# A decoder layer on eight cores: the written-out order of work on TensorE, ScalarE, VectorE and GpSimd is replaced by another order of the same steps

## The chip, the cores and the metric

The kernel runs on one Trainium2 chip, on all eight of its cores at once. Every core takes 4 of the 32 batches and works alone; nothing is exchanged between cores. The metric is the time on the device of the slowest core. Engines are named as the profile names them: PE is TensorE (PEld its weight loads), DVE is VectorE, ACT is ScalarE, POOL is GpSimd, SP is SyncE, which only starts transfers.

## What is computed

One decoder layer in float32 for x of shape (32, 128, 256), 16 heads of 16 columns, three sublayers, each on a layer norm and each added back to x:

```python
x = x + attn(_layernorm(x), Wq, Wk, Wv, Wo)                 # causal, 128 tokens, softmax over keys
x = x + xattn(_layernorm(x), ctx, mask, mask, fside, ...)   # q from x, k and v from ctx, biases,
                                                            # logits + fside (128 x 128 per batch)
x = x + ffn(_layernorm(x), w_gate, w_up, w_down)            # inner size 1024
# ffn: _bitlinear(silu(_bitlinear(x, w_gate)) * _bitlinear(x, w_up), w_down)
# _bitlinear: rows rounded to 8 bits by their own largest value,
#             weights rounded to -1, 0 or 1 by the mean size of the whole matrix
```

In the cross attention the values are computed from the projected keys. The rounding of the weights needs the mean of all their sizes first, then a rounding, then a clip.

## The kernel before, in words

**Units.** A core has 4 batches (B = 4), and each goes through a self attention and a cross attention. These are 8 units, numbered u = 0 to 7: units 0 to 3 are the self attentions of batches 0 to 3, units 4 to 7 their cross attentions. Then each batch b = 0 to 3 goes through the feed-forward part. The cross attention of batch b needs its self attention done; the feed-forward part of b needs unit b + 4.

**A unit's steps.** The 16 heads are worked in 4 groups of 4 heads (g), the scores in 2 pairs of groups. For a unit u:

- `plain_scores(u, pair)` (PE) writes queries x keys into banks 0 and 1; `row_max(u, g)` (DVE, L1142) takes each row's largest value from them, `split_max(u)` (DVE, L1149 and L1151) cuts the 16 values into two bf16 parts, `turn_max(u)` (PE, L503) turns them into bank 0 and `maxima(u)` (ACT, L827) copies them out. `plain_scores(u + 1, 0)` waits for that copy, because it writes bank 0 again.
- `turned_scores(u, pair)` (PE, L518 to L533) writes the scores again, with keys on the partitions and the largest values taken off, into banks 2 and 3; `leads(u, g)` and `fulls(u, g)` (ACT, L835 and L841) take the exponential twice, once as f16 and once as f32; `rests(u, g)` (POOL, L1555) is their difference; `weighted_values(u, g)` (PE, L554 to L556) multiplies both with the values.
- `normalise(u)` (DVE, L1156 to L1158) divides, once all four groups are there; `turn_y(u)` (PE, L565), `turned_y(u)` (ACT, L845) and `project(u)` (PE, L576) are the output projection; `residual(u)` (DVE, L1167 or L1170, then L1172 and L1174) adds it to x and takes mean and variance; `rsqrt(u)` (POOL, L1560 and L1562).
- Before a cross unit u + 4: `query_rows(u)` (DVE, L1178), `turn_query_rows(u)` (PE, L585), `cross_queries(u, weights)` (PE, L604; it also sums the weight sizes, L600), `query_leads(u)` and `query_rests(u)` (ACT, L858; DVE, L1187), `pick_queries(u)` (PE, L433: the queries are picked into stacks of 64 rows), `stacked_queries(u)` on ACT (L875) and on DVE (L1193). `add_output_bias(u)` (POOL, L1582) adds the output bias to x and waits for `query_rows(u)`.
- Before all of this stand the projections of the self attention, the picks of its stacks (`pick_self(b, which)` on PE, `picked_lead` on ACT, `picked_rest` on DVE), and the keys and values of the cross attention (`cross_key_columns`, `cross_value_pair` and, for the values' second parts, `cross_value_rows`, `cross_value_lead`, `cross_value_rest`).

**The feed-forward part.** For batch b: `ffn_rows(b)` (DVE, L1178), `ffn_range(b)` (DVE, L1205 to L1212), `ffn_round` or `round_rows` (DVE or ACT, L905), `turn_ffn_rows(b)` (PE, L624), `turned_ffn_rows(b)` (ACT, L880), and for two halves j `gate_up(b, j)` (PE, L644), `gate_tanh` (ACT, L889), `gate_product` (DVE, L1226), `up_copy` with `products` on POOL (L895, L1599) or `vector_products` on DVE (L1233), `half_range` (DVE, L1239); then `product_range` (DVE, L1250 to L1255), `round_products` (ACT, L901), `turn_c` (PE, L655), `turned_products` (ACT, L918), `down(b)` (PE, L668), and the last additions. The three weight matrices are made ternary beside the attention: `weight_size` (ACT, L865), `weight_scale` (DVE), `round_weight` (ACT, L871), `ternary_top` and `ternary_floor` (DVE, L1295 and L1300); gate_up(0, 0) needs those of gate and up, down(0) those of down.

**What sets the order.** Nothing is scheduled by a tool. Each engine has a function that calls the steps in the order in which they are written (from L669 on PE, L962 on ACT, L1391 on DVE, L1619 on POOL), and an engine runs its queue strictly in that order. A step starts with waits for semaphores, which count how many steps of another engine are done; a step whose wait is not met holds everything behind it on its engine:

```python
            def plain_scores(u, pair):

                if pair == 0:
                    wait(pe, mt_ready, u)
                    if is_cross(u):
                        pe.wait_ge(k2_in, H2 * SLOTS * 16)
                        pe.wait_ge(q2s_act, u - B + 1)
```

## Time and profile before

| | us |
|---|---|
| median of 3 runs (126.7 to 128.55) | 126.76 |
| the profiled execution | 127.2 |
| its span on the slowest core (core 7) | 125.4 |
| spans of the other cores | 122.9 to 124.5 |
| busy on that core: PE, PEld | 108.1, 78.7 |
| busy on that core: DVE, ACT, POOL | 95.4, 91.1, 70.9 |

The profiled execution lies 0.4 us above the median, and its span 1.8 us under its own time. No engine is busy throughout: the span is made of stages in which different engines are full, and of hand-overs between them. The chain that ended last is 48% PE, 20% DVE, 11% ACT, 7% issue (time in which an engine waited for nothing that the profile shows), 6% DMA and 3% POOL. A busy PE is not PE at its peak, as its matmuls overlap.

### The profile page before, as it was taken

How to read it: one execution, taken by the hardware profiler on the slowest of the kernel's cores; microseconds unless marked ns; L12 is line 12 of the kernel's file. 1: busy time of each engine (PE TensorE's matmuls, PEld its weight loads, DVE VectorE, ACT ScalarE, POOL GpSimd, SP SyncE). 2: the span in 40 equal slices, each digit the busy share in tenths (PEclk: the TensorE clock that was granted, in tenths of full speed). 3: DMA queues.
4: the chain of work that ended last, by engine and by line, in shares of the span. 5: the costliest groups of instructions: out<-in, count | busy, mean ns of one | idle time of the engine just before them, and what ended most of it. 6: DMA issues, size and time to landing. Idle time of an engine off the chain costs nothing.

```text
span 125.4 us, 3623 instructions; the slowest of 8 cores (122.9 to 125.4 us)
## 1 busy us (share of the span) xinstructions
PE 108.1 (86%) x1413; PEld 78.7 (63%) x1413; DVE 95.4 (76%) x251; ACT 91.1 (73%) x181; POOL 70.9 (57%) x83
## 2 busy tenths in 40 slices
PE   5989799998789977997999999999998849586771
PEld 1339698766779867785686758767666437252450
DVE  3366749999897784769379889899498896999951
ACT  4123665598798476899899997996995857697850
POOL 1066349176747572993876766357897844230820
PEclk9999999999999999999999999999999985999999
DMA  1999978000849999800000000000000000000012
GB/s 45 258 239 289 255 206 219 1 5 5 254 110 146 114 317 392 269 10 0 0 5 0 0 5 0 0 5 0 3 5 0 3 0 0 0 5 0 23 61 84
DMA packets 8752, 10.45 MB, mean 83 GB/s; under 512 B 1312, under 2 KB 7584, under 8 KB 8608
## 3 DMA queue, kind: packets, MB, share of 16 engines
q1 hardware_dynamic: 8592, 10.17, 30.2%
q8 instruction: 11, 0.18, 0.6%
q10 hardware_dynamic: 144, 0.07, 0.3%
q14 instruction: 5, 0.04, 0.2%
HBM read 9.18 MB, written 1.05 MB: 82 GB/s over the span
## 4 chain that ended last, share of the span: by engine, by line
PE 48%; DVE 20%; ACT 11%; issue 7%; DMA 6%; POOL 3%; SPq 2%; DVEq 0%; ACTq 0%
DMA w_raw<-in_wv 6%; PE bank L407 5%; DVE neg_max L1142 5%; PE bank L576 5%; PE bank L433 4%; PE bank L464 3%; PE bank L518 3%; PE bank L528 3%; PE bank L494 2%; PE bank L384 2%; PE bank L533 2%; ACT p_full L841 2%; PE bank L565 2%; PE bank L520 2%; PE bank L487 2%
## 5 line engine op out<-in xcount | busy, mean ns | idle before, releaser
L1555 POOL TENSOR_TENSOR p_lo<-p_full,p_hi 128x512 f16<-128x512 f32 x32 | 37.2, 1169 | 20.3 <-ACT p_full L841 20.3
L835 ACT ACTIVATE p_hi<-bank 128x512 f16<-128x512 f32 x32 | 19.3, 606 | 7.9 <-PE bank L533 7.7
L1142 DVE TENSOR_REDUCE neg_max<-bank 128x4 f32<-128x512 f32 x32 | 20.6, 681 | 4.8 <-PE bank L494 4.8
L841 ACT ACTIVATE p_full<-bank 128x512 f32<-128x512 f32 x32 | 19.5, 614 | 0.0
L1599 POOL TENSOR_TENSOR c<-c,gate 128x512 f32<-128x512 f32 x5 | 6.4, 1281 | 10.0 <-DVE gate L1226 8.7
L576 PE MATMUL bank<-wo,yt 128*128 128x256 f32 x32 | 9.7, 430 | 0.5 <-ACT yt L845 0.5
L359 PE MATMUL bank<-filler 128*128 128x512 bf16 x17 | 6.7, 572 | 1.5 <-DVE filler L1344 1.5
L518 PE MATMUL bank<-pos_hi,ident_r 128*128 128x512 f32 x16 | 7.5, 468 | 0.2
L464 PE MATMUL bank<-head_bits 64*128 64x256 bf16 x64 | 6.6, 273 | 1.1 <-ACT nm_t L827 0.7
L655 PE MATMUL bank<-ident,c 128*128 128x128 f32 x32 | 5.4, 300 | 2.3 <-ACT c L901 1.9
L1335 DVE CAST stack_self<-bank 128x512 f16<-128x512 f32 x8 | 5.5, 686 | 2.4 <-PE bank L433 2.3
L889 ACT ACTIVATE tanh<-bank,gate_scale 128x512 f32<-128x512 f32 x8 | 5.5, 689 | 2.4 <-issue 2.4
L576 PEld LDWEIGHTS bank<-wo,yt 128*128 128x128 f32 x32 | 5.9, 207 | 1.6 <-ACT yt L845 0.7
L655 PEld LDWEIGHTS bank<-ident,c 128*128 128x128 f32 x32 | 4.0, 155 | 4.0 <-ACT c L901 2.9
L528 PE MATMUL bank<-nm_t,head_bits 64*128 64x128 bf16 x128 | 6.3, 217 | 0.0
L1226 DVE SCALAR_TENSOR_TENSOR gate<-tanh,bank 128x512 f32<-128x512 f32 x8 | 5.3, 681 | 1.4 <-ACT tanh L889 1.3
L520 PE MATMUL bank<-pos_lo,ident_r 128*128 128x512 f32 x16 | 6.3, 394 | 0.0
L528 PEld LDWEIGHTS bank<-nm_t,head_bits 64*128 64x128 bf16 x128 | 4.4, 94 | 3.1 <-issue 2.9
L554 PE MATMUL bank<-v_self,p_hi 128*128 128x17 f16 x64 | 6.0, 172 | 0.2 <-ACT stack_self L940 0.2
L668 PE MATMUL bank<-t_down,cq_t 128*128 128x256 bf16 x32 | 4.6, 274 | 1.7 <-ACT cq_t L918 1.7
L554 PE MATMUL bank<-v_cross,p_hi 128*128 128x17 f16 x64 | 5.9, 172 | 0.1
L487 PE MATMUL bank<-pos_n,ident_r 128*128 128x512 f32 x16 | 5.9, 452 | 0.0
(188 smaller groups left out, 342.7 us busy)
## 6 DMA issues: line engine op xcount, KB each, us to landing
stack_cross<-parts_k SPq DMA_DIRECT2D x8, 128.0 KB, 4.9
w_raw<-in_gate SPq DMA_DIRECT2D x1, 1024.0 KB, 9.8
ffn_b<-in_up SPq DMA_DIRECT2D x1, 1024.0 KB, 12.0
ffn_c<-in_down SPq DMA_DIRECT2D x1, 1024.0 KB, 14.3
x<-in_x SPq DMA_DIRECT2D x2, 256.0 KB, 4.8
w_raw<-in_wk SPq DMA_DIRECT2D x2, 256.0 KB, 8.2
w_raw<-in_wv SPq DMA_DIRECT2D x2, 256.0 KB, 8.9
ctx_t<-in_ctx_t SPq DMA_DIRECT2D x1, 512.0 KB, 9.6
```

What stands on the lines that cost most here:

```text
L464: nc.tensor.matmul(over_heads_at(out, i * HALF_T), head_rows[rows, H8 + 2 * turned + i, :], over_heads(head_rows[rows, H8 + 4, turned * HA ...
L487: nc.tensor.matmul(out[:, :], ident_r[:, :], over_heads(pos_n[:, u % B, :]), start=True, stop=False, skip_group_check=True)
L518: nc.tensor.matmul(out[:, :], ident_r[:, :], over_heads(pos_hi[:, u % B, :]), start=True, stop=False, skip_group_check=True)
L520: nc.tensor.matmul(out[:, :], ident_r[:, :], over_heads(pos_lo[:, u % B, :]), start=False, stop=False, skip_group_check=True)
L528: nc.tensor.matmul(out[:, j * T:(j + 1) * T], head_rows[base:base + STACK, hd % H8, :], nm_t[u % 2][base:base + STACK, :], start=False, st ...
L554: nc.tensor.matmul(out, p_hi[:, hd, :], vh, start=True, stop=False)
L576: last = nc.tensor.matmul(w_bank[:, D:2 * D], yt[:, k, :], w[:, k, :], start=(k == 0), stop=(k == KT - 1))
L655: last = nc.tensor.transpose(second_banks(b)[half][:, j * T:(j + 1) * T], c[b % 2][:, col:col + P], ident[:, :])
L835: nc.scalar.activation(p_hi[:, first:first + HG, :], rows, ACT.Exp)
L841: nc.scalar.activation(p_full[g % 2][:, :, :], rows, ACT.Exp).then_inc(exp_done, 1)
L1142: nc.vector.tensor_reduce(neg_max[:, first:first + HG], s_bank[g % 2][:, :].rearrange("p (h t) -> p h t", t=T), AXX, ALU.max, negate=True) ...
L1555: nc.gpsimd.tensor_tensor(p_lo[:, first:first + HG, :], p_full[g % 2][:, :, :], p_hi[:, first:first + HG, :], ALU.subtract).then_inc(pl_do ...
```

## The change

The lists of calls are written in another order on all four engines. No step is added, removed or altered, and no wait, buffer, bank or transfer is changed: each list has the same calls as before (146 on PE, 169 on ACT, 151 on DVE, 67 on POOL). SP's queue is untouched. The diff is long; its core:

```diff
--- before.py
+++ after.py
 (PE, around units 2 to 5)
-            turn_y(1)
             plain_scores(3, 1)
             turned_scores(2, 1)
+            cross_queries(0, ())
             project(1)
-            cross_queries(0, ())
+            weighted_values(2, 0)
             turn_max(3)
-            weighted_values(2, 0)
-            turned_scores(3, 0)
             weighted_values(2, 1)
             pick_queries(0)
+            turned_scores(3, 0)
             weighted_values(2, 2)
             weighted_values(2, 3)
+            plain_scores(4, 0)
             turn_query_rows(1)
-            plain_scores(4, 0)
             turn_y(2)
             cross_queries(1, ())
-            project(2)
             plain_scores(4, 1)
             turned_scores(3, 1)
             pick_queries(1)
+            project(2)
+            turn_max(4)
             weighted_values(3, 0)
-            turn_max(4)
             weighted_values(3, 1)
-            turn_query_rows(2)
+            plain_scores(5, 0)
             turned_scores(4, 0)
-            plain_scores(5, 0)
             weighted_values(3, 2)
             weighted_values(3, 3)
+            turn_query_rows(2)
+            plain_scores(5, 1)
             cross_queries(2, (0, 1))
             turn_y(3)
-            plain_scores(5, 1)
             turned_scores(4, 1)
             project(3)
+            weighted_values(4, 0)
             turn_max(5)
-            weighted_values(4, 0)
+            pick_queries(2)
             weighted_values(4, 1)
-            pick_queries(2)
             turned_scores(5, 0)
...
 (ACT, around units 3 and 4)
-            picked_lead(3, 0)
+            fulls(1, 0)
             leads(1, 1)
-            fulls(1, 0)
             fulls(1, 1)
+            turned_y(0)
             picked_lead(3, 1)
             leads(1, 2)
+            fulls(1, 2)
             leads(1, 3)
-            fulls(1, 2)
-            turned_y(0)
             fulls(1, 3)
             maxima(2)
             leads(2, 0)
-            cross_value_lead(0)
+            leads(2, 1)
             fulls(2, 0)
-            leads(2, 1)
             fulls(2, 1)
             turned_query_rows(0)
             turned_y(1)
-            cross_value_lead(1)
+            cross_value_lead(0)
             leads(2, 2)
             fulls(2, 2)
+            query_leads(0, ())
             leads(2, 3)
             fulls(2, 3)
             maxima(3)
-            query_leads(0, ())
+            cross_value_lead(1)
+            stacked_queries(0)
+            leads(3, 1)
             leads(3, 0)
             fulls(3, 0)
-            stacked_queries(0)
-            leads(3, 1)
             fulls(3, 1)
             turned_query_rows(1)
             weight_size(0, 0)
             turned_y(2)
             query_leads(1, ())
             weight_size(0, 1)
-            weight_size(1, 0)
             leads(3, 2)
+            leads(3, 3)
+            fulls(3, 2)
             stacked_queries(1)
-            fulls(3, 2)
-            leads(3, 3)
             maxima(4)
             fulls(3, 3)
...
 (DVE, start)
@@ -1389,21 +1389,21 @@
                                         of_pair(part["k1"][:, 0, :, :], j), ALU.subtract).then_inc(k_lo, 1)
 
             filler_sets()
+            ident_lead()
             one_sets()
             row_stats(0)
-            ident_lead()
             normed_rows(0)
...
 (DVE, around units 3 to 5)
             split_max(3)
+            query_rests(0)
             residual(1)
-            query_rests(0)
+            stacked_queries(0)
             query_rows(1)
-            stacked_queries(0)
             normalise(2)
             row_max(4, 0)
             row_max(4, 1)
             query_rests(1)
-            residual(2)
             row_max(4, 2)
             row_max(4, 3)
             split_max(4)
+            stacked_queries(1)
+            residual(2)
+            row_max(5, 0)
             query_rows(2)
-            stacked_queries(1)
-            row_max(5, 0)
+            row_max(5, 1)
             normalise(3)
-            row_max(5, 1)
+            row_max(5, 2)
             weight_scale(0, 2)
+            row_max(5, 3)
             weight_scale(1, 2)
-            row_max(5, 2)
-            row_max(5, 3)
+            split_max(5)
             query_rests(2)
-            split_max(5)
-            ternary_top(0, 0)
-            ternary_top(0, 1)
             residual(3)
             stacked_queries(2)
             query_rows(3)
...
 (DVE, end of the attention and feed-forward)
             residual(5)
             gate_product(0, 0)
+            ternary_top(2, 0)
             ffn_rows(1)
             ffn_range(1)
+            gate_product(0, 1)
             normalise(6)
+            vector_products(0, 1)
             half_range(0, 0)
-            gate_product(0, 1)
-            vector_products(0, 1)
             half_range(0, 1)
+            product_range(0)
             residual(6)
-            product_range(0)
+            ternary_top(2, 1)
+            normalise(7)
+            gate_product(1, 0)
             ffn_rows(2)
+            gate_product(1, 1)
             ffn_range(2)
-            gate_product(1, 0)
-            normalise(7)
-            gate_product(1, 1)
-            ternary_top(2, 0)
-            ternary_top(2, 1)
             half_range(1, 0)
             residual(7)
             half_range(1, 1)
             product_range(1)
+            ffn_rows(3)
             ternary_floor(2, 0)
-            ffn_rows(3)
             ternary_floor(2, 1)
+            gate_product(2, 0)
             ffn_range(3)
-            gate_product(2, 0)
             gate_product(2, 1)
             vector_products(2, 1)
...
 (POOL, units 1 to 4)
             rsqrt(0)
+            add_output_bias(0)
+            turned_bias_rest()
             rests(2, 0)
             rests(2, 1)
             rests(2, 2)
+            rests(2, 3)
             rsqrt(1)
-            rests(2, 3)
+            rests(3, 0)
+            add_output_bias(1)
             cross_value_rest(0)
-            rests(3, 0)
-            turned_bias_rest()
             rests(3, 1)
+            rests(3, 2)
             rsqrt(2)
-            rests(3, 2)
             rests(3, 3)
-            add_output_bias(0)
+            cross_value_rest(1)
+            add_output_bias(2)
             rests(4, 0)
-            add_output_bias(1)
-            cross_value_rest(1)
             rests(4, 1)
             rests(4, 2)
             rsqrt(3)
-            add_output_bias(2)
+            add_output_bias(3)
             rests(4, 3)
```

What stands in the queues, at three places. In these rows a name is the tile that is written, `<-` what is read, and `[waits ...]` the semaphores waited for. First PE at the change from unit 4 to unit 5: L585 is `turn_query_rows(2)`, L518 to L533 are `turned_scores(4, 0)`, L487 and L494 `plain_scores(5, 0)`. Before:

```order
L585 MATMUL bank<-ident,q_rows 128x128 [waits q2s_act,qr_ready]
L585 MATMUL bank<-ident,q_rows 128x128
L518 MATMUL bank<-pos_hi,ident_r 128x512 [waits exp_done,post_lo,mt_ready]
L520 MATMUL bank<-pos_lo,ident_r 128x512
L518 MATMUL bank<-pos_hi,ident_r 128x512 [waits exp_done]
L520 MATMUL bank<-pos_lo,ident_r 128x512
L528 MATMUL bank<-nm_t,head_bits 128x128 x8
L533 MATMUL bank<-stack_cross 128x128 x8
L487 MATMUL bank<-pos_n,ident_r 128x512 [waits posn_ready,q2s_dve,ident_ready,q2s_act,max_done,k2_in,mt_ready]
L487 MATMUL bank<-pos_n,ident_r 128x512 [waits max_done]
L494 MATMUL bank<-stack_cross 128x128 x8
```

And now:

```order
L487 MATMUL bank<-pos_n,ident_r 128x512 [waits posn_ready,q2s_dve,ident_ready,q2s_act,max_done,k2_in,mt_ready]
L487 MATMUL bank<-pos_n,ident_r 128x512 [waits max_done]
L494 MATMUL bank<-stack_cross 128x128 x8
L518 MATMUL bank<-pos_hi,ident_r 128x512 [waits exp_done,post_lo,mt_ready]
L520 MATMUL bank<-pos_lo,ident_r 128x512
L518 MATMUL bank<-pos_hi,ident_r 128x512 [waits exp_done]
L520 MATMUL bank<-pos_lo,ident_r 128x512
L528 MATMUL bank<-nm_t,head_bits 128x128 x8
L533 MATMUL bank<-stack_cross 128x128 x8
```

`plain_scores(5, 0)` now comes first, and `turn_query_rows(2)` stands some 25 rows further down, behind four groups of weighted values.

Second, DVE at the end of the attention: L1178 is `ffn_rows(2)`, L1205 to L1212 `ffn_range(2)`, L1226 `gate_product`, L1156 to L1158 `normalise(7)`. Before:

```order
L1178 TENSOR_SCALAR f_rows<-x,row_mv,row_rstd 128x256 [waits rs_ready,hqt_ps,q_step]
L1205 TENSOR_REDUCE act_inv<-f_rows 128x1 [waits fr_step]
L1206 TENSOR_SCALAR amax<-act_inv 128x1 [waits fr_step]
L1207 RECIPROCAL act_inv<-amax 128x1 [waits fr_step]
L1209 TENSOR_SCALAR gate_scale<-amax,gate_col 128x1 [waits col_step]
L1211 TENSOR_SCALAR row_scale<-act_inv 128x1 [waits fr_step]
L1212 SCALAR_TENSOR_TENSOR prod_scale<-amax,prod_col 128x1
L1226 SCALAR_TENSOR_TENSOR gate<-tanh,bank 128x512 [waits c_pool,th_done]
L1156 TENSOR_SCALAR l_safe<-bank 128x16 [waits pv_done]
L1157 RECIPROCAL l_inv<-l_safe 128x16 [waits y_step]
L1158 TENSOR_TENSOR y<-bank,l_inv 128x256 [waits y_step]
L1226 SCALAR_TENSOR_TENSOR gate<-tanh,bank 128x512 [waits c_pool,th_done]
```

And now:

```order
L1295 TENSOR_SCALAR t_down<-ffn_c 128x1024 [waits w_round]
L1156 TENSOR_SCALAR l_safe<-bank 128x16 [waits pv_done]
L1157 RECIPROCAL l_inv<-l_safe 128x16 [waits y_step]
L1158 TENSOR_TENSOR y<-bank,l_inv 128x256 [waits y_step]
L1226 SCALAR_TENSOR_TENSOR gate<-tanh,bank 128x512 [waits c_pool,th_done]
L1178 TENSOR_SCALAR f_rows<-x,row_mv,row_rstd 128x256 [waits rs_ready,hqt_ps]
L1226 SCALAR_TENSOR_TENSOR gate<-tanh,bank 128x512 [waits c_pool,th_done]
L1205 TENSOR_REDUCE act_inv<-f_rows 128x1 [waits fr_step]
L1206 TENSOR_SCALAR amax<-act_inv 128x1 [waits fr_step]
L1207 RECIPROCAL act_inv<-amax 128x1 [waits fr_step]
L1209 TENSOR_SCALAR gate_scale<-amax,gate_col 128x1 [waits col_step]
L1211 TENSOR_SCALAR row_scale<-act_inv 128x1 [waits fr_step]
```

`normalise(7)` now stands ahead of both gate products of batch 1 and of the rows and the range of batch 2, and behind half a clip of the down weights (L1295).

Third, POOL from unit 1 to unit 4: L1555 is `rests`, L1560 and L1562 `rsqrt`, L1582 `add_output_bias`, L1586 `cross_value_rest`, L1578 `turned_bias_rest`. Before, the first `add_output_bias` stood behind 16 `rests`:

```order
L1555 TENSOR_TENSOR p_lo<-p_full,p_hi 128x512 [waits exp_done]
L1578 TENSOR_TENSOR pos_lo<-side_t,pos_hi 128x512 [waits post_hi]
L1555 TENSOR_TENSOR p_lo<-p_full,p_hi 128x512 [waits exp_done]
L1560 TENSOR_TENSOR row_ve<-row_mv,eps_col 128x1 [waits ve_ready]
L1562 TENSOR_TENSOR row_rstd<-row_ve,minus_half 128x1 [waits ve_step]
L1555 TENSOR_TENSOR p_lo<-p_full,p_hi 128x512 [waits exp_done] x2
L1582 TENSOR_TENSOR x<-x,bias_o 128x256 [waits qr_ready]
L1555 TENSOR_TENSOR p_lo<-p_full,p_hi 128x512 [waits exp_done]
L1582 TENSOR_TENSOR x<-x,bias_o 128x256 [waits qr_ready]
L1586 TENSOR_TENSOR v_cross<-h,v_cross 128x32x16 [waits v2_hi]
```

Now the same queue, from `rsqrt(0)` on:

```order
L1560 TENSOR_TENSOR row_ve<-row_mv,eps_col 128x1 [waits ve_ready]
L1562 TENSOR_TENSOR row_rstd<-row_ve,minus_half 128x1 [waits ve_step]
L1582 TENSOR_TENSOR x<-x,bias_o 128x256 [waits qr_ready]
L1578 TENSOR_TENSOR pos_lo<-side_t,pos_hi 128x512 [waits post_hi]
L1555 TENSOR_TENSOR p_lo<-p_full,p_hi 128x512 [waits exp_done] x4
L1560 TENSOR_TENSOR row_ve<-row_mv,eps_col 128x1 [waits ve_ready]
L1562 TENSOR_TENSOR row_rstd<-row_ve,minus_half 128x1 [waits ve_step]
L1555 TENSOR_TENSOR p_lo<-p_full,p_hi 128x512 [waits exp_done]
L1582 TENSOR_TENSOR x<-x,bias_o 128x256 [waits qr_ready]
L1586 TENSOR_TENSOR v_cross<-h,v_cross 128x32x16 [waits v2_hi]
L1555 TENSOR_TENSOR p_lo<-p_full,p_hi 128x512 [waits exp_done] x2
L1560 TENSOR_TENSOR row_ve<-row_mv,eps_col 128x1 [waits ve_ready]
```

Each `add_output_bias`, which waits for `qr_ready` (DVE's `query_rows`), now stands earlier among the `rests`: the first behind 8 of them, the fourth (not shown) ahead of `rests(4, 3)`, where it stood behind all of unit 6.

## Rows read from the trace of the kernel before

**Rows 1.** The page: span, and busy time of each engine with its share.

```profile
span 125.4 us, 3623 instructions; the slowest of 8 cores (122.9 to 125.4 us)
...
PE 108.1 (86%) x1413; PEld 78.7 (63%) x1413; DVE 95.4 (76%) x251; ACT 91.1 (73%) x181; POOL 70.9 (57%) x83
...
PEclk9999999999999999999999999999999985999999
```

**Rows 2.** Cores: span and granted clock of the fastest and slowest.

```profile
core 6: 122.9 us, clock 1.000
...
core 7: 125.4 us, clock 0.986
```

**Rows 3.** Windows of core 7: length, busy PE, PEld, DVE, ACT, POOL, clock, DMA.

```profile
60.00:80.00 20.00, 19.81 (x295) 14.53 (x292) 15.97 (x45) 18.65 (x39) 13.41 (x15) 1.00 0.01 2
...
80.00:100.00 20.00, 18.84 (x234) 12.21 (x234) 16.40 (x49) 16.52 (x32) 15.51 (x18) 1.00 0.01 2
```

**Rows 4.** Timeline, start: us, duration, line, tiles, [idle before, and its releaser].

```profile
4.85 0.75 DVE L1364 BATCH_NORM_STATS2 stats<-x 128x6 f32<-128x256 f32 x2 [2.30 <-DMA x<-in_x]
...
11.63 0.62 ACT L823 CAST wv_hi<-w_raw 128x512 fp32r<-128x512 f32 x1 [1.98 <-DMA w_raw<-in_wv]
```

**Rows 5.** DMA issues: queue, size, us to landing.

```profile
ident<-in_ident ACTq DMA_DIRECT2D x1, 64.0 KB, 3.4
```

**Rows 6.** Timeline of DVE, units 4 and 5.

```profile
56.90 0.41 DVE L1170 TENSOR_TENSOR x<-bank,x 128x256 f32<-128x256 f32 x1
...
57.91 1.25 DVE L1142 TENSOR_REDUCE neg_max<-bank 128x4 f32<-128x512 f32 x2
...
59.20 0.18 DVE L1149 CAST nm<-neg_max 128x32 bf16<-128x32 f32 x1
...
63.37 0.69 DVE L1142 TENSOR_REDUCE neg_max<-bank 128x4 f32<-128x512 f32 x1 [2.85 <-PE bank L494]
```

**Rows 7.** Timeline of ACT, unit 4 and start of unit 6.

```profile
57.27 1.05 ACT L865 ACTIVATE t_up<-ffn_b 128x1024 bf16<-128x1024 f32 x1
...
60.22 0.29 ACT L827 COPY nm_t<-bank 128x128 bf16<-128x128 bf16 x1
...
83.50 0.60 ACT L835 ACTIVATE p_hi<-bank 128x512 f16<-128x512 f32 x1
```

**Rows 8.** Timeline of PE, units 2 and 5.

```profile
47.71 0.34 PE L533 MATMUL bank<-stack_self 64*128 64x128 f16 x6 [1.40 <-issue]
...
60.57 0.50 PE L518 MATMUL bank<-pos_hi,ident_r 128*128 128x512 f32 x1
...
62.29 0.73 PE L487 MATMUL bank<-pos_n,ident_r 128*128 128x512 f32 x2
```

**Rows 9.** Timeline of PE from the last weighted value.

```profile
100.58 0.17 PE L556 MATMUL bank<-v_cross,p_lo 128*128 128x17 f16 x1
...
104.15 1.92 PE L576 MATMUL bank<-wo,yt 128*128 128x256 f32 x4
```

**Rows 10.** Timeline of DVE, end of the attention and last row.

```profile
99.04 1.14 DVE L1178 TENSOR_SCALAR f_rows<-x,row_mv,row_rstd 128x256 f32<-128x256 f32 x1 [0.19 <-POOL row_rstd L1562]
...
101.85 0.17 DVE L1156 TENSOR_SCALAR l_safe<-bank 128x16 f32<-128x16 f32 x1
...
106.11 0.48 DVE L1167 SCALAR_TENSOR_TENSOR x<-bank,nan_col,x 128x256 f32<-128x256 f32 x1 [0.95 <-PE bank L576]
...
122.80 0.48 DVE L1273 SCALAR_TENSOR_TENSOR x<-bank,down_scale,x 128x256 f32<-128x256 f32 x1 [0.70 <-PE bank L668]
```

**Rows 11.** Line L1178, all its instructions: ns min/median/max, first and last start.

```profile
L1178 DVE TENSOR_SCALAR q_rows<-x,row_mv,row_rstd x4: 404/578/1008, 43.5 to 72.1; 128x256 f32<-128x256 f32 x4
...
L1178 DVE TENSOR_SCALAR f_rows<-x,row_mv,row_rstd x4: 408/412/1137, 83.4 to 109.2; 128x256 f32<-128x256 f32 x4
```

**Rows 12.** Timeline of POOL beside the slowest of these.

```profile
98.88 1.16 POOL L1555 TENSOR_TENSOR p_lo<-p_full,p_hi 128x512 f16<-128x512 f32 x1
```

**Rows 13.** Instructions that write or read x: POOL's addition of the bias.

```profile
L1582 POOL TENSOR_TENSOR x<-x,bias_o x4: 726/731/738, 62.2 to 92.8; 128x256 f32<-128x256 f32 x4
```

196 lines of the change are left out of this document (100 added, 96 removed).

## The prediction, made before the changed kernel had run

> **What bounds the kernel now.** I read the page first, then the cores, then the engines by stage, then each queue's timeline. The page shows DVE busy for 95.4 us of a span of 125.4, ACT for 91.1 and PE for 108.1 [rows 1]: no engine fills the span, so what an order of steps can win is idle time between them. The cores do the same work, yet one takes 122.9 us and the slowest 125.4 [rows 2]; the profile is that of the slowest. By stages, ACT is the fullest engine that does not overlap itself: in 60 to 80 us it is busy for 18.65 of 20, in 80 to 100 for 16.52 [rows 3]. Two exponentials for each group of heads and the sizes and roundings of the weights all pass through it. From 60 to 80 us at most 20 - 18.65 = 1.35 us can therefore be won there, and from 80 to 100 at most 3.48. After 100 us the attention is over and a chain of hand-overs of the last batch sets the end.
>
> **The change, part by part.** Every wait and every duration is known from the trace; new is only who stands behind whom. So I laid the new queues out: each step starts at the later of two times, the end of the step before it on its engine and the end of what it waits for, with the durations of the rows. Below are the places at which this comes out otherwise than before. No transfer is issued by a moved step: the only queue that issues any during the work is SP's, whose order is the same, and it is let go by DVE's parts of the cross keys, which come later by the two column operations of nan_masks, now ahead of them, and have several microseconds of slack before unit 4.
>
> *The start (nothing, between 0 and +0.6 us).* The copy of ident now stands ahead of DVE's small sets and so ahead of the statistics of x, which start at 4.85 when x lands [rows 4]. ident lands 3.4 us after an issue at 0.7 [rows 5], so the copy ends near 4.3; the sets behind it take about 1.2 us by my estimate and end near 5.5: the statistics may start 0.6 us late. The cover is ACT's wait for the third weight matrix, which lands at 11.63 whatever the order [rows 4], and query_lead(0) stands behind it. I take 0; the picks and leads that change places before 30 us fill the same waits.
>
> *Units 0 to 3 (0.5 us won, between -0.5 and +1).* maxima(1) goes ahead of a lead of 0.5 us, normalise(0) and project(0) go earlier by some 2 us, but the third pair of scores still waits for PE's full queue, and cross_value_lead(1), which stood where ACT was idle, now stands where it is full and costs 0.5.
>
> *Unit 4 to unit 5 (most of the attention's gain).* Before, DVE takes residual(2) from 56.90 to 57.91 ahead of the last two row_max of unit 4, and split_max(4) starts at 59.20 [rows 6]. Now residual(2) stands behind it: 1.0 us. cross_queries(0) ahead of project(1) and cross_queries(1) ahead of project(2) bring what these row_max wait for some 0.9 us earlier. split_max(4) so starts near 57.3. ACT cannot follow all of this: maxima(4) was at 60.22; a weight_size of 1.05 us that stood ahead of it [rows 7] now stands behind, and with what is won before and the 0.5 lost it comes near 58.7. Next, PE runs plain_scores(5, 0) directly behind it. Before, turned_scores(4, 0) stood in between, from 60.57 to 62.29 [rows 8], and DVE waited 2.85 us for these scores, until 63.37 [rows 6]. Now row_max(5, 0) can start near 63.37 - 1.5 - 1.7 = 60.2. The 3.2 us do not reach the end: ACT takes over as the late one. It can give back its idle 1.35 us and about 0.4 us that it is ahead when it comes in, 1.75 together, so leads(6, 0) moves from 83.50 [rows 7] to about 81.75. That is the term: -1.75.
>
> *One wait that stays.* The longest stall of PE, 1.40 us with nothing to wait for in the middle of turned_scores(2, 1) [rows 8], is no matter of order, and I leave it in place.
>
> *The end of the attention (-1.35).* The last weighted value of unit 7 starts at 100.58 [rows 9]. normalise(7) starts only at 101.85, behind ffn_rows(2), which alone took 1.14 us, ffn_range(2) and a gate product [rows 10]. Now it stands ahead of all three, behind half a clip of 0.69 us that ends before the values are there. That gives 101.85 - 100.75 = 1.1 us. Another 0.25 us comes out of ACT's idle time in 80 to 100 us: turned_y(6) behind fulls(7, 2) and gate_tanh(0, 1) ahead of leads(7, 1) fill waits there. With the 1.75, normalise(7) starts at 101.85 - 3.1 = 98.75.
>
> *From there to the end (0, between -0.5 and +0.7).* Before, residual(7) comes at 106.11, 4.26 us behind normalise(7), after a wait of 0.95 for PE [rows 10]: project(7) alone takes 1.92 us there [rows 9], in the slice in which the clock's line shows a 5, 1.2 of 2.4 GHz [rows 1]. Now DVE sets it: normalise(7) 0.9 us, two gate products 1.3 and a range 1.0 (one of each fills 100.18 to 101.85), rows 0.4, half a range 0.6, together 4.2. So residual(7) comes near 103.0, and a clock at either level changes nothing, as PE is done at 102.7 by my layout. Behind it the steps are the same, but ffn_range(3) now has a gate product and both clips ahead of it: 0.7 us later for it, and as much earlier for the product of batch 2. The last row of DVE, at 122.80 [rows 10], comes near 119.7.
>
> **The sum.** -1.75 - 1.35 + 0 = -3.1 us. Against the profiled execution of 127.2 us that makes 124.1. The median of the runs lies 0.4 under it, so 126.76 - 3.1 = 123.66, and I take **123.7 us**. A difference of about 2% (2.5 us, 124.2) is what a measurement of this kernel can tell from no change.
>
> **Rivals.**
>
> *A smaller gain: ACT gives the attention's part back.* The total of ACT's work is the same, and every microsecond of weight rounding that now stands later must still be done before gate_up(0, 0) or turned_c. If the idle 1.35 us shows up again at other steps, only the 1.1 us of normalise(7) and a little of the rest stays: 126.76 - 1.4 = 125.4. For it speaks that ACT had no more than 1.35 idle in 20 us; against it, that the longest waits there were for PE's scores, which come earlier now.
>
> *DVE and POOL collide more.* ffn_rows(2) took 1.14 us where its like takes 0.41: POOL's rests stood from 98.88 to 100.04, and DVE's row ended at 100.18, as if it had run only behind it [rows 10, 11, 12]. Of 8 such rows at least 3 were slowed, by up to 0.73. The Trainium skill ("SBUF — State Buffer", section "SBUF: two separate sides") says that the port pair shared by the two engines is an exclusive lock, held for the whole instruction, and the other engine blocks. By that rule, the trace agrees: 0.73 is most of what was left of POOL's 1.16. It speaks against this change, which puts two more kinds of steps from SBUF to SBUF, clips and rows, beside POOL's rests. Four more collisions of 0.7 on the path give 126.76 - 3.1 + 2.8 = 126.5.
>
> *Slower: POOL waits for DVE.* Each add_output_bias now stands ahead of rests whose exponentials are ready. It takes 0.73 us [rows 13] and first waits for query_rows, that for rsqrt, that for residual. By my layout add_output_bias(3) holds rests(4, 3) from 68.8, when its exponential is done, to 70.8, and weighted_values(4, 3) needs the result at 73.3: 1.3 us of slack are left after the 1.2 of rests [rows 12]. From the point where residual(3) comes more than 1.3 us later than I have it, this decides. The same loop stands at units 1, 2 and 3, where DVE's queue waits for rsqrt in query_rows while row_max stands behind it. At 2.0 us (0.73 and a wait of 1.3) for each of three units it gives 126.76 - 3.1 + 6.0 = 129.7. Against it: before, these residuals came early enough to leave POOL idle for most of such stretches.
>
> That the change does nothing cannot be: the queues run as written.
>
> **The numbers.** Forecast 55% (own range 121.9 to 124.9; four fifths of it below 124.2), smaller gain 27% (124.2 to 126.2), collisions 10% (125.5 to 127.5), POOL's wait 8% (127.5 to 131). Faster by over 2%: 0.45 from the forecast, and 0.07 for a smaller gain that is not that small, 0.52. Slower by over 2% (129.3): half of the last, and a little for what I do not see, 0.07. Within: 0.41. The range that leaves out 2 in 10 goes from 121.7 to 127.0.
>
> **What would show it.** Right: DVE's wait before row_max(5, 0) falls from 2.85 us to under 1; maxima(4) at 58 to 59.5; leads(6, 0) at 81 to 82.5; normalise(7) starts within 0.3 us of the last weighted value and before 99.8; residual(7) waits for nothing from PE. Wrong: POOL idle ahead of an add_output_bias for over a microsecond with an exponential done; ACT's idle time in 60 to 100 us not smaller than the 4.83 us of now; rows of L1178 above 0.7 us more than three times. What would make it wrong above all is my layout's hand-overs, which I took at their shortest: over some hundred of them on the path, 0.02 us each is 2 us, though those of the kernel before have the same.

## The result and the profile after

The changed kernel takes **123.51 us** (median of 4 runs, 122.52 to 123.75), the kernel before 126.84 beside it: a ratio of 0.973, 95% interval 0.968 to 0.978, faster. The forecast was 123.7. How the gain comes about takes most of what follows. In some executions of any of these kernels the cores of one die run slower, at a lower clock, and the ratios leave such executions out.

First the cores. The profiled execution took 123.75 us; columns are the span and the mean granted clock, to be held against [rows 2]:

```profile
core 2: 119.6 us, clock 1.000
core 5: 122.0 us, clock 0.986
core 6: 119.6 us, clock 1.000
die 0 (median of its cores): 120.1 us, clock 1.000
die 1 (median of its cores): 120.5 us, clock 0.998
```

The fastest core went from 122.9 to 119.6, the slowest from 125.4 to 122.0. Core 5 is 1.5 us slower than its die's median, and it is the profiled one. The page of it (busy time, then the clock in 40 slices, against [rows 1]):

```profile
PE 107.5 (88%) x1413; PEld 78.4 (64%) x1413; DVE 95.8 (79%) x251; ACT 90.9 (75%) x181; POOL 72.2 (59%) x83
PEclk9999999995899999999999999999999999999999
```

No engine's work changed by more than 1.3 us (POOL, 70.9 to 72.2). The fall of the clock at slices 33 and 34 is gone; another stands at 27 to 34 us, on this core alone. The stages (columns as in [rows 3]; ACT was 18.65 and 16.52 there):

```profile
60.00:80.00 20.00, 19.73 (x278) 14.49 (x277) 17.44 (x45) 19.59 (x41) 14.28 (x15) 1.00 0.01 2
80.00:100.00 20.00, 18.63 (x262) 12.18 (x257) 17.96 (x54) 15.34 (x31) 13.90 (x16) 1.00 0.01 2
```

ACT is now full for all but 0.41 us of 60 to 80. The places that the prediction named, on core 5, DVE first (start, duration, [wait and its releaser]; before: [rows 6, 10]):

```profile
57.44 0.18 DVE L1149 CAST nm<-neg_max 128x32 bf16<-128x32 f32 x1
59.86 0.69 DVE L1142 TENSOR_REDUCE neg_max<-bank 128x4 f32<-128x512 f32 x1 [0.40 <-PE bank L494]
98.59 0.17 DVE L1156 TENSOR_SCALAR l_safe<-bank 128x16 f32<-128x16 f32 x1
102.65 0.48 DVE L1167 SCALAR_TENSOR_TENSOR x<-bank,nan_col,x 128x256 f32<-128x256 f32 x1
119.33 0.48 DVE L1273 SCALAR_TENSOR_TENSOR x<-bank,down_scale,x 128x256 f32<-128x256 f32 x1 [0.71 <-PE bank L668]
```

split_max(4) at 57.44 (forecast 57.3), row_max(5, 0) at 59.86 (60.2) with a wait of 0.40 in place of 2.85, normalise(7) at 98.59 (98.75), residual(7) at 102.65 (103.0) with no wait, the last row at 119.33 (119.7). On ACT (against [rows 7]): maxima(4) at 58.39 (58.7) and leads(6, 0) at 81.87 (81.75), where the row joins two leads.

```profile
58.39 0.32 ACT L827 COPY nm_t<-bank 128x128 bf16<-128x128 bf16 x1
81.87 1.08 ACT L835 ACTIVATE p_hi<-bank 128x512 f16<-128x512 f32 x2 [0.42 <-PE bank L533]
```

**But core 5 is not a typical core.** It starts late:

```profile
25.39 0.43 DVE L1305 TENSOR_SCALAR key_neg<-key_neg 128x512 f32<-128x512 f32 x1 [1.86 <-DMA nan_col<-in_mask_t]
26.84 1.27 POOL L1574 TENSOR_TENSOR pos_n<-side_n,key_neg 128x512 fp32r<-128x512 f32 x1 [5.09 <-DMA side_t<-in_side_t]
29.14 0.60 ACT L835 ACTIVATE p_hi<-bank 128x512 f16<-128x512 f32 x1 [2.38 <-PE bank L533]
```

Masks and sides land late there, and leads(0, 0) start at 29.14 against 27.07 on the median core. The two windows that the prediction gave for maxima(4) and leads(6, 0) were hit on this core alone; on the median core the two steps start at 56.55 and 79.99. So the start of the same steps is compared on all eight cores of both traces; this table of medians is worked out from their timelines (us). In unit 3 the first leads are (3, 0) before and (3, 1) after, as the order of ACT has changed there:

| step | before | after | won |
|---|---|---|---|
| leads(0, 0) | 27.04 | 27.07 | 0.0 |
| first leads of unit 3 | 49.50 | 49.42 | 0.1 |
| split_max(4) | 57.70 | 55.59 | 2.1 |
| leads(4, 0) | 60.89 | 59.70 | 1.2 |
| leads(6, 0) | 82.03 | 79.99 | 2.0 |
| leads(7, 0) | 89.97 | 88.22 | 1.7 |
| normalise(7) | 100.38 | 96.71 | 3.7 |
| residual(7) | 104.14 | 100.77 | 3.4 |
| last row of DVE | 121.01 | 117.45 | 3.6 |

Two rows near these medians, core 3 of before and core 7 of after:

```profile
82.05 0.60 ACT L835 ACTIVATE p_hi<-bank 128x512 f16<-128x512 f32 x1
80.13 1.09 ACT L835 ACTIVATE p_hi<-bank 128x512 f16<-128x512 f32 x2 [0.41 <-PE bank L533]
```

At leads(6, 0) 2.0 us are won, at leads(7, 0) 1.7, the rest behind it. (Where the expectations below give 80.43 for leads(6, 0) and 1.1 us won at leads(7, 0), the timelines show 79.99 and 1.7.) Part of the rest is clock. From residual(6) to residual(7) cores 0 to 2 of before take 9.0 us, cores 3 and 6, which have no fall of the clock there, 8.2; six of the eight cores have the fall. After, all eight take 5.8 and none has a fall there (residual(6) itself moved back behind other steps, so the 5.8 is not to be held against the 8.2). From leads(6, 0) to the last row of DVE the median core takes 39.03 us before, core 6, without the fall, 38.25, and every core of the changed kernel 37.46: 0.8 us of order and 0.8 of clock.

### The profile page after: what moved, and what is told of

It reads as the page before. It is cut to its first block, busy times and chain, and to the rows that moved or that the text cites. A ratio compares the mean times of both kernels' runs of the same rounds, so it can differ in the third digit from the quotient of the medians.

```text
span 122.0 us, 3622 instructions; the slowest of 8 cores (119.6 to 122.0 us)
## 1 busy us (share of the span) xinstructions
PE 107.5 (88%) x1413; PEld 78.4 (64%) x1413; DVE 95.8 (79%) x251; ACT 90.9 (75%) x181; POOL 72.2 (59%) x83
## 3 DMA queue, kind: packets, MB, share of 16 engines
HBM read 9.18 MB, written 1.05 MB: 84 GB/s over the span
## 4 chain that ended last, share of the span: by engine, by line
PE 42%; DVE 14%; ACT 13%; SPq 11%; DMA 9%; issue 5%; POOL 4%; DVEq 0%; ACTq 0%; POOLq 0%
DMA nan_col<-in_mask_t 9%; PE bank L576 4%; PE bank L433 4%; PE bank L464 3%; PE bank L644 3%; DVE neg_max L1142 3%; PE bank L494 3%; PE bank L487 3%; ACT p_hi L835 3%; ACT tanh L889 3%; PE bank L528 3%; PE bank L407 2%; PE bank L604 2%; PE bank L533 2%; POOL c L1599 2%
## 5 line engine op out<-in xcount | busy, mean ns | idle before, releaser
L1555 POOL TENSOR_TENSOR p_lo<-p_full,p_hi 128x512 f16<-128x512 f32 x32 | 37.8, 1190 | 17.1 <-ACT p_full L841 16.9
L835 ACT ACTIVATE p_hi<-bank 128x512 f16<-128x512 f32 x32 | 18.8, 605 | 7.3 <-PE bank L533 7.0
L841 ACT ACTIVATE p_full<-bank 128x512 f32<-128x512 f32 x32 | 19.0, 614 | 0.0
L464 PE MATMUL bank<-head_bits 64*128 64x256 bf16 x64 | 7.1, 284 | 2.5 <-DVE stack_self L1335 1.9
L576 PE MATMUL bank<-wo,yt 128*128 128x256 f32 x32 | 8.8, 398 | 0.3 <-ACT yt L845 0.3
L655 PE MATMUL bank<-ident,c 128*128 128x128 f32 x32 | 4.7, 279 | 3.9 <-ACT c L901 3.3
L518 PE MATMUL bank<-pos_hi,ident_r 128*128 128x512 f32 x16 | 7.3, 453 | 0.3 <-ACT p_full L841 0.3
L655 PEld LDWEIGHTS bank<-ident,c 128*128 128x128 f32 x32 | 3.4, 140 | 5.6 <-ACT c L901 3.2
L940 ACT CAST stack_self<-bank 128x512 f16<-128x512 f32 x8 | 4.6, 587 | 2.8 <-PE bank L433 2.8
L576 PEld LDWEIGHTS bank<-wo,yt 128*128 128x128 f32 x32 | 5.4, 189 | 1.1 <-ACT yt L845 0.4
L487 PE MATMUL bank<-pos_n,ident_r 128*128 128x512 f32 x16 | 5.7, 437 | 0.2 <-issue 0.2
L1226 DVE SCALAR_TENSOR_TENSOR gate<-tanh,bank 128x512 f32<-128x512 f32 x8 | 5.4, 682 | 0.6 <-ACT tanh L889 0.6
```

The source lines that it names most:

```text
L464: nc.tensor.matmul(over_heads_at(out, i * HALF_T), head_rows[rows, H8 + 2 * turned + i, :], over_heads(head_rows[rows, H8 + 4, turned * HA ...
L487: nc.tensor.matmul(out[:, :], ident_r[:, :], over_heads(pos_n[:, u % B, :]), start=True, stop=False, skip_group_check=True)
L576: last = nc.tensor.matmul(w_bank[:, D:2 * D], yt[:, k, :], w[:, k, :], start=(k == 0), stop=(k == KT - 1))
L655: last = nc.tensor.transpose(second_banks(b)[half][:, j * T:(j + 1) * T], c[b % 2][:, col:col + P], ident[:, :])
L835: nc.scalar.activation(p_hi[:, first:first + HG, :], rows, ACT.Exp)
L841: nc.scalar.activation(p_full[g % 2][:, :, :], rows, ACT.Exp).then_inc(exp_done, 1)
```

## The experiments

Four kernels splice the two orders together, each engine's list cut where both lists have issued the same steps: a **first** part (PE to pick_queries(1), ACT to weight_size(0, 1), DVE to query_rests(1), POOL to add_output_bias(2)), a **middle** part (PE to turned_scores(7, 1), ACT to fulls(7, 0), DVE to gate_product(0, 0), POOL to rests(7, 1)) and a **last** part. The others move single steps. They were run in three groups, each beside the kernel before; the ratio is to that kernel in the same group. For e7 there is no ratio, and its trace stands for it. The last two columns are the medians, over the cores, of what each core takes in two stretches: a = from its first leads of unit 3 to leads(6, 0), b = from there to the last row of DVE. They leave out what happens ahead of unit 3, which differs from core to core even under the same order, and are the better measure of one step (us).

| kernel | ratio to before (95%) | last row of DVE, median core | fastest core | a | b |
|---|---|---|---|---|---|
| before | 1 | 121.01 | 120.26 | 32.62 | 39.03 |
| changed | 0.973 (0.968 to 0.978) | 117.45 | 116.94 | 30.57 | 37.46 |
| e1 first part only | 1.020 (1.009 to 1.031) | 123.14 | 121.88 | 35.04 | 39.05 |
| e2 middle only | 1.024 (1.016 to 1.032) | 124.17 | 122.65 | 34.05 | 40.20 |
| e3 last only | 1.002 (0.997 to 1.007) | 121.13 | 119.87 | 33.17 | 37.96 |
| e5 first and middle | 0.995 (0.989 to 1.002) | 120.46 | 119.19 | 30.59 | 40.22 |
| e4 changed, scores back | 0.981 (0.976 to 0.987) | 118.44 | 117.92 | 31.49 | 37.46 |
| e7 before, scores ahead | none | 123.08 | 121.88 | 34.71 | 39.08 |
| e11 before, unit 4 group | 1.008 (1.004 to 1.013) | 123.38 | 121.52 | 33.62 | 39.05 |
| e9 changed, normalise(7) back | 0.985 (0.980 to 0.990) | 120.19 | 119.64 | 30.58 | 40.03 |
| e6 before, normalise(7) ahead | 1.024 (1.014 to 1.034) | 123.36 | 122.29 | 32.49 | 41.00 |
| e10 the same, PE following | 1.023 (1.016 to 1.031) | 124.09 | 122.92 | 32.66 | 41.39 |
| e8 changed, sides early | 0.978 (0.973 to 0.984) | 117.55 | 116.95 | 30.59 | 37.46 |
| e12 changed, top behind | 0.967 (0.962 to 0.972) | 117.56 | 117.16 | 30.58 | 37.46 |

### Are the parts worth what the sum says? (e1, e2, e3, e5)

> The order of the change up to unit 3 alone (PE up to pick_queries(1), ACT up to weight_size(0, 1), DVE up to query_rests(1), POOL up to cross_value_rest(1) and add_output_bias(2)), that of before behind it. Theory of the prediction: this part wins little by itself, 0.3 to 0.8 us, since leads(2, 0) and leads(3, 0) start at the same time in both traces (medians over the cores 41.86 and 41.99, 49.50 and 49.42) and residual(2) again stands ahead of the last row_max of unit 4: 126.3 us, leads(4, 0) near 60.4. Rival, the parts only work together: 126.8, nothing. Rival, the earlier cross_queries carry the gain of the attention alone: 125.3.

> The order of the change from unit 4 to the first steps of unit 7 alone (PE from project(2) to turned_scores(7, 1), ACT to fulls(7, 0), DVE to gate_product(0, 0), POOL to rests(7, 1)), before's order ahead of it and behind it. Theory of the prediction: the attention's gain of 1.75 us lies here, less what the earlier cross_queries gave: -1.3 us, 125.5, leads(6, 0) near 80.9 on the median core (82.03 before, 80.43 with the whole change). Rival, ACT gives it back: within 0.4 us of 126.8. Rival, this part is all: 124.0.

> The order of the change from the middle of unit 7 to the end alone, before's order ahead of it. Theory of the prediction: -1.35 us from normalise(7) ahead of the rows of batch 2. To this comes what the trace of before shows on 5 of 8 cores: the granted clock falls at 100 to 106 us, and from residual(6) to residual(7) they take 9.0 us where the cores without the fall take 8.2; if the new order keeps that fall away, the slowest core wins up to 0.8 more. 125.1 us, with 4.26 us from normalise(7) to residual(7) unchanged. Rival, the end of attention is set by ACT and PE and not by DVE: -0.3, 126.5. Rival, this part is all of the gain: 123.5.

> The changed kernel with its last part put back: order of the change up to the first steps of unit 7 (PE to turned_scores(7, 1), ACT to fulls(7, 0), DVE to gate_product(0, 0), POOL to rests(7, 1)), order of before behind. The last part alone on top of before won only about 0.1 us. Theory of the prediction: it is worth 1.35 us, 124.9. Rival read from the medians over the cores: of 3.5 us won, 1.1 are there at leads(7, 0) and 2.4 come behind it, so 125.9. Rival, it is worth nothing, as on top of before: 123.6.

All four expectations of the prediction's theory missed, e1 and e2 in sign; in e3 and e5 it was nearer to the rivals (126.5 and 125.9). By their ratios the three parts alone are 4.6% slower together, while the whole is 2.7% faster: the parts are no terms of a sum. (On the median core of the traces the end moves by +2.1, +3.2 and +0.1 us, against -3.6.) e1 shows why, on DVE of core 6:

```profile
55.76 0.42 DVE L1170 TENSOR_TENSOR x<-bank,x 128x256 f32<-128x256 f32 x1 [1.78 <-PE bank L576]
```

The new PE order has project(2) behind plain_scores(4, 1), turned_scores(3, 1) and pick_queries(1); that is right only because DVE's residual(2) now stands behind split_max(4). With before's DVE order residual(2) waits 1.78 us for it, on all eight cores, the last row_max of unit 4 stand behind it, and split_max(4) comes at 58.22 on the median core, later than the 57.70 of before. Not all of e1's loss is this: on six of its cores the clock also falls in the attention (0.86 to 0.97 on average from 40 to 90 us), and on cores 6 and 7, where it does not, stretch a takes 33.75 us and not 35.04 (before: 32.62).

e3 is not nothing either. Its stretch b is 37.96 against 39.03; held against before's core 6, without a fall of the clock, it is 0.3 us of order, and the rest is the clock, which falls there on three cores of e3 and six of before. In e3's trace about as much is lost ahead of the part that was changed, in before's own order; why the ratio shows nothing of it either is not settled. e2 is slow in both stretches, by 1.4 and by 1.2 us, and in the second its order is that of before, which takes as long there in e5 (40.22): what the middle part hands over does not suit it.

e5 then prices the last part on top of the other two: 3.0 us on the median core, 2.8 of them in stretch b. In e5 the clock falls again on 6 of 8 cores there. On the two without a fall, cores 2 and 6, DVE takes 36.0 us from split_max(7) to its last row against 34.0 in the changed kernel, on cores 0 and 1 it takes 36.8 and 36.9: 2.0 us of order and 0.8 to 0.9 of clock. The last part is so worth 0.3 us of order in one surrounding and 2.0 in the other. Without it, 0.6 us (median) to 1.1 (fastest) of the attention's gain is left at the end, and the ratio is no longer told from 1.

### The scores of unit 5 (e4, e7, e11)

```
e4, PE of the changed kernel        e7, PE of the kernel before
-plain_scores(5, 0)                 -turn_query_rows(2)
 turned_scores(4, 0)                +plain_scores(5, 0)
+plain_scores(5, 0)                  turned_scores(4, 0)
                                    -plain_scores(5, 0)
                                    (turn_query_rows(2) now last)
```

> The changed kernel with one step of PE put back: plain_scores(5, 0) behind turned_scores(4, 0). Theory of the prediction: row_max(5, 0) comes 1.7 us later and DVE waits for it again, ACT loses most of its 1.2 us at leads(5, 0): +1.0 us, 124.5. Rival, ACT has enough other work (weight sizes and roundings) and nothing is lost: 123.5. Rival, the leads of unit 4 come 1.7 us earlier and ACT wins: 123.0.

> The kernel before with one place of PE changed: plain_scores(5, 0) directly behind weighted_values(3, 1), turned_scores(4, 0) and turn_query_rows(2) behind it, as in the change. Taking this back in the changed kernel cost 1.0 us on every core. Theory: it is worth the same by itself, DVE's wait of 2.85 us ahead of row_max(5, 0) falls by 1.5, end 125.8. Rival: leads(4, 0) come 1.7 us later, ACT has nothing to put there in this order, and it is slower: 127.8. Rival, no difference: 126.8.

The same swap is worth 1.0 us in the changed kernel (every step from residual(3) on is 1.0 later in e4, as expected) and costs 1.6 (fastest core) to 2.1 in the kernel before, the rival of e7 (e7 also puts turn_query_rows(2) behind both). PE and ACT of e7, core 3:

```profile
59.26 0.71 PE L487 MATMUL bank<-pos_n,ident_r 128*128 128x512 f32 x2 [0.67 <-ACT nm_t L827]
62.01 0.60 ACT L835 ACTIVATE p_hi<-bank 128x512 f16<-128x512 f32 x1 [1.55 <-PE bank L533]
```

plain_scores(5, 0) can't begin before maxima(4) has emptied its bank, and turned_scores(4, 0), whose bias matmuls had begun at once before, now stands behind it. ACT waits 1.55 us for leads(4, 0), where it waited 0.34 (core 6 of before). In the changed kernel ACT has maxima(4) 2.7 us earlier (core 6: 56.05 against 58.71) and two sizes of 1.05 us to do meanwhile, and waits 0.26. e11 took only what the prediction's working of this term named as its parts in units 4 and 5, and not what it says of PE's cross_queries and project:

```
DVE   stacked_queries(1), residual(2), row_max(5, 0), query_rows(2),
      in this order, behind split_max(4)
ACT   weight_size(1, 0) behind maxima(4)
PE    plain_scores(5, 0) ahead of turned_scores(4, 0),
      turn_query_rows(2) behind weighted_values(3, 3)
POOL  rsqrt(2) behind rests(3, 2)
```

> The kernel before with the steps of the unit 4 to 5 term alone: residual(2) and query_rows(2) behind split_max(4) (and rsqrt(2) on POOL behind rests(3, 2)), weight_size(1, 0) behind maxima(4) on ACT, plain_scores(5, 0) ahead of turned_scores(4, 0) on PE. The swap on PE alone made the kernel slower by 1.9 us, because turned_scores(4, 0) then waited behind scores whose bank came free only with maxima(4). Theory of the prediction: split_max(4) 1.0 earlier, maxima(4) 1.3 earlier, then the swap costs ACT nothing: leads(4, 0) no later than before, leads(6, 0) 1.0 earlier, 126.0. Rival, in before's order behind unit 5 the gain is given back: 126.9. Rival, the swap costs ACT more than the rest gives: 127.8.

It is slower, ratio 1.008, the rival. Its leads(6, 0) come 2.2 us later on the median core, but more than half of that is there before the first step that was moved: stretch a is only 1.0 us longer. On core 5, whose clock never fell:

```profile
54.73 1.08 PE L576 MATMUL bank<-wo,yt 128*128 128x256 f32 x4
56.64 1.29 DVE L1142 TENSOR_REDUCE neg_max<-bank 128x4 f32<-128x512 f32 x2 [0.44 <-PE bank L494]
59.58 0.73 PE L487 MATMUL bank<-pos_n,ident_r 128*128 128x512 f32 x2 [0.64 <-ACT nm_t L827]
```

Counted from the first leads of unit 3, split_max(4) comes 0.86 us earlier (8.32 to 7.46, median of the cores), so residual(2) gave nearly the 1.0 us of the prediction. maxima(4) comes only 0.6 earlier (9.34 to 8.73), as ACT's queue is full there, and leads(4, 0) 0.6 later (11.50 to 12.10): plain_scores(5, 0), the last row, waits for maxima(4), and turned_scores(4, 0) stand behind it. That the swap is what costs is read from the rows; e11 without it was not run. In the changed kernel the same three lie at 6.18, 7.13 and 10.28. What is missing in e11 stands in its first row: project(2), 1.08 us, is still ahead of plain_scores(4, 1) on PE, and the row_max wait 0.44 for it. The prediction's "cross_queries(1) ahead of project(2)" was so before as well; what the change does is to put project(2) behind plain_scores(4, 1), turned_scores(3, 1) and pick_queries(1). e1 has this without DVE's move, e11 has DVE's without this, and both are slower.

### normalise(7) (e9, e6, e10)

```
e9, DVE of the changed kernel       e6, DVE of the kernel before
-normalise(7)                       +normalise(7)
 gate_product(1, 0)                  ffn_rows(2)
 ffn_rows(2)                         ffn_range(2)
 ffn_range(2)  (was behind            gate_product(1, 0)
+normalise(7)   gate_product(1, 1))  -normalise(7)

e10 = e6 and on PE turn_ffn_rows(2) behind turn_c(0, 1)
```

> The changed kernel with one step of DVE put back: normalise(7) behind gate_product(1, 0), ffn_rows(2) and ffn_range(2), PE's order left as changed (turn_y(7) and project(7) ahead of turn_ffn_rows(2)). Theory: these three steps are 0.7 + 0.4 + 1.0 = 2.1 us on DVE, so normalise(7) is 2.1 us later, PE's turn_y(7) and turn_ffn_rows(2) behind it too, and the end moves by most of it: +1.8 us, 125.3. Rival: only the 1.1 us of the prediction come back, 124.6. Rival: other things than the place of normalise(7) carry the last part, 123.6.

> The kernel before with one step of DVE moved: normalise(7) ahead of ffn_rows(2), ffn_range(2) and gate_product(1, 0). Theory of the prediction (the step of 1.1 us on DVE): normalise(7) starts 1.1 us earlier and up to that reaches residual(7): 125.9 against 126.8. Rival: in PE's queue of before turn_y(7) stands behind turn_ffn_rows(2), which needs the very rows that are now later, so turn_y(7) comes later than before: 127.5, residual(7) 0.7 us later.

> The kernel before with two steps moved together: on DVE normalise(7) ahead of ffn_rows(2), ffn_range(2) and gate_product(1, 0), and on PE turn_ffn_rows(2) behind turn_c(0, 1), so that turn_y(7) and project(7) no longer wait for the rows of batch 2. The DVE step alone made the kernel 2.4 us slower on the median core. Theory: with PE's queue following, normalise(7) and residual(7) come 1.1 us earlier than before and the end 0.7 to 1.0: 126.0 against 126.9. Rival: batch 2's gate comes later by what batch 3's gains, 126.9. Rival: still slower, 128, then the cause of the loss was not PE's queue.

In the changed kernel its place is worth 2.7 us (median and fastest core). From residual(6) to the last row DVE takes 22.4 us on all cores of the changed kernel, 24.3 on cores 2, 5 and 6 of e9, whose clock does not fall there, and 25.1 on core 1, whose clock does: 1.9 us of order, as the theory had it, and 0.8 of clock. On core 6 residual(7) waits for PE again:

```profile
102.87 0.48 DVE L1167 SCALAR_TENSOR_TENSOR x<-bank,nan_col,x 128x256 f32<-128x256 f32 x1 [0.94 <-PE bank L576]
```

In the kernel before the same move costs 2.0 to 2.4 us (2.0 in stretch b), and with PE's queue following still 2.7 to 3.1 (2.4 in stretch b). My expectation that PE's queue was the cause fell with e10. Its core 4, DVE, then ACT, then PE:

```profile
98.89 0.17 DVE L1156 TENSOR_SCALAR l_safe<-bank 128x16 f32<-128x16 f32 x1 [2.01 <-PE bank L556]
99.73 0.40 DVE L1178 TENSOR_SCALAR f_rows<-x,row_mv,row_rstd 128x256 f32<-128x256 f32 x1
101.19 0.51 ACT L905 ACTIVATE f_round<-f_rows,row_scale 128x256 f32<-128x256 f32 x1 [3.07 <-DVE row_scale L1211]
101.61 0.67 ACT L889 ACTIVATE tanh<-bank,gate_scale 128x512 f32<-128x512 f32 x1
103.03 1.09 PE L655 MATMUL bank<-ident,c 128*128 128x128 f32 x4 [2.73 <-ACT c L901]
103.91 1.91 PE L576 MATMUL bank<-wo,yt 128*128 128x256 f32 x4
```

DVE waits 2.01 us ahead of normalise(7), as on all cores of e6 and e10, with ffn_rows(2) and ffn_range(2) behind it, whose inputs are ready. On ACT round_rows(2) waits 3.07 us for them, and behind it stand gate_tanh(1, 1), round_products(0, 0) and turned_y(7). PE then has nothing for 2.73 us, and behind that its clock is at the lower of its two levels: project(7) takes 1.91 us (1.13 on core 6 of before, at 1.0). In the changed kernel round_rows(2) stands behind turned_y(7) and up_copy(1, 1) on ACT, and half a clip fills DVE until the values come.

That is not all, for in e10 residual(7) does not wait for PE on any core. The rival of the prediction in which DVE and POOL collide is seen here, on core 4 of e10, then core 0 of e6, then core 6 of before:

```profile
102.91 2.62 DVE L1295 TENSOR_SCALAR t_down<-ffn_c 128x1024 bf16<-128x1024 f32 x2
103.72 1.26 POOL L1599 TENSOR_TENSOR c<-c,gate 128x512 f32<-128x512 f32 x1 [0.41 <-ACT c L895]
106.05 0.47 DVE L1167 SCALAR_TENSOR_TENSOR x<-bank,nan_col,x 128x256 f32<-128x256 f32 x1
103.13 1.54 DVE L1295 TENSOR_SCALAR t_down<-ffn_c 128x1024 bf16<-128x1024 f32 x2
106.08 0.48 DVE L1167 SCALAR_TENSOR_TENSOR x<-bank,nan_col,x 128x256 f32<-128x256 f32 x1 [0.82 <-PE bank L576]
101.79 1.29 DVE L1295 TENSOR_SCALAR t_down<-ffn_c 128x1024 bf16<-128x1024 f32 x2
```

The two clips take 2.62 us in place of 1.29, on all cores of e10 (0.94 and 1.76) and on three of e6, and each ends 0.55 us behind a product of POOL (on core 4 of e10 at 103.85 and 105.53; the products end at 103.30 and 104.98). From residual(6) to residual(7) core 4 of e10 takes 11.17 us, core 6 of before 8.23; DVE's own queue accounts for nearly all of the 2.9, with 2.2 of idle time more and 1.3 of slower clips, less 0.7 as ffn_rows(2) is not slowed there. On the five cores of e6 on which the second clip is not slowed, residual(7) waits 0.6 to 0.8 for PE instead. No run moved ACT's steps or the clips as well. So the 2.01 us of waiting is shown as the first loss, on DVE and by itself; how the rest divides between ACT's place of round_rows(2), the lower clock and the clips is open.

### What sets the slowest core, and two further versions (e8, e12)

```
e8, SP of the changed kernel: key_neg, key_col, nan_col, side_n, side_t
    ahead of wo1, wq2, bias_q, bias_o
e12, DVE of the changed kernel: ternary_top(1, 0) behind split_max(6)
```

> The changed kernel with five transfers of SP's queue (masks and sides, L326 to L330) ahead of four that are needed much later (wo1, wq2, bias_q, bias_o, L322 to L325). In the changed kernel POOL waits 2.22 us (core 0) and 5.09 us (core 5, the slowest) for side_t before pos_n, the first turned scores wait for pos_n, and the whole lag of the slowest core over the median, 1.9 us, is there at leads(0, 0). Theory: the slowest core no longer lags, and the others gain the little between the transfer and the next bound (leads(0, 0) of 27.07 near 26.7): 122.3. Rival: the lag moves to another transfer, or ACT's copies ahead of leads(0, 0) bound it on all cores: 123.5.

> The changed kernel with ternary_top(1, 0), 0.68 us, behind split_max(6) instead of ahead of it. In the changed kernel split_max(6) is the one place at which nearly nothing was won over before (75.31 against 75.84 on the median core). Theory: maxima(6) stands behind ACT's full queue anyway, so split_max(6) comes 0.6 earlier and the end not at all: 123.5. Rival: leads(6, 0), which waited 0.42 us for PE, come 0.4 earlier and so does the end: 123.1.

e8 does what it says, POOL no longer waits for side_t on any core, and it brings nothing: 123.50 us against 123.51. One core still lags, by 1.8 us (1.9 in the changed kernel), for another transfer, the fifth weight matrix; from core 6 of e8:

```profile
18.86 0.62 ACT L823 CAST wv_hi<-w_raw 128x512 fp32r<-128x512 f32 x1 [3.18 <-DMA w_raw<-in_wv]
w_raw<-in_wv SPq DMA_DIRECT2D x2, 256.0 KB, 9.9
```

The second row is the median time from issue to landing, 9.9 us, against 8.2 on core 0. The rival held: the lag moved. On the other cores leads(0, 0) stay near 27.2, behind ACT's own cross_key_lead. e12: split_max(6) 0.5 us earlier, leads(6, 0) and the end where they were (117.56 against 117.45). Its 123.48 us is no gain on 123.51, though the ratios differ a little, as the kernel before was itself 0.8% apart between the two (medians of 127.82 and 126.84). Neither beats the changed kernel.

## Why the prediction was right, and where its steps were not

- **The start, 0.** Held on the median core (leads(0, 0) at 27.04 and 27.07). What I did not foresee is the late transfer on one core; before, core 7 lagged too, by 0.7 us at leads(0, 0) and 1.5 at split_max(4). Which core is late, and whether one is, changes from execution to execution.
- **Units 0 to 3, 0.5 won.** Missed, inside its bounds: 0.1 at the first leads of unit 3. normalise(0) and residual(0) come 2.1 to 2.2 us earlier, and the leads of unit 3 do not follow.
- **Unit 4 to 5, -1.75.** As a size it held: -2.0 at leads(6, 0). In its working, residual(2) held too (0.86 us in e11 for the 1.0). The 0.9 us credited to cross_queries(1) ahead of project(2) names a place that did not change; project(2) behind the scores of unit 4 is what changed. And the scores of unit 5 do not win by themselves: e7 shows them as a loss, and e11 is slower as well. The gain sits in several queues at once. The swap's own share in the new order, 1.0 us, is shown by e4.
- **The stall of 1.40 us on PE stays, as it is no matter of order.** Wrong. On cores 2 to 5 of before it was 0.31 to 0.59, on cores 0, 1 and 6 none is shown there, so its length differs from core to core under one order. But that it comes at all goes with the order. The seven kernels with before's order up to unit 3 (before, e2, e3, e6, e7, e10, e11) show such stalls of PE in the middle of turned_scores(2, 1) or in a cross_queries on 46 of their 56 cores, 0.26 to 2.48 us long; the seven with the new first part show none above 0.25 us on any core. A core of before without one in turned_scores(2, 1) takes 22.0 us from leads(0, 0) to the first leads of unit 3, core 7 takes 23.57, the cores of the changed kernel 22.1 to 22.7. What in the order does it is open. Beside that of [rows 8], one from core 5 of e11:

```profile
46.93 0.34 PE L533 MATMUL bank<-stack_self 64*128 64x128 f16 x6 [1.57 <-issue]
```

- **End of the attention, -1.35.** As a size it held, and a little more: from leads(6, 0) to normalise(7) the median core takes 16.72 us in place of 18.35, so 1.6 us are won. As an argument it was too narrow: the last part as a block is worth 2.0 without and 2.8 with a fall of the clock (e5). The 1.1 us worked out from DVE's queue alone is 1.9 in the new order, 2.7 with the fall (e9), and a loss in the old (e6, e10), where DVE waits for the values with ready rows behind it. The prediction never named ACT's place of round_rows(2), which the traces of e6 and e10 show as a wait of 3.07 us.
- **To the end, 0; DVE and not PE sets residual(7); a clock at either level changes nothing.** The first two held: from normalise(7) to the last row the median core takes 20.7 us in place of 20.6, and residual(7) waits for nothing on any core. The 4.2 us laid out from normalise(7) to residual(7) are 4.06. They were held against the 4.26 of core 7, whose clock fell; cores 3 and 6 of before, without the fall, take 3.2, so in order alone this stretch is 0.8 us longer than before. The clock I can't confirm: no core of the changed kernel had a fall there. That the fall went away is itself part of the gain, up to 0.8 us of the cores that had it, and no term had it.
- **Rivals.** *Smaller gain*: not seen at the end; e5 is what it would have looked like. *Collisions*: of the rows of L1178 on core 5 only one, at 60.47 with 1.17 us, was above 0.7, so the rival's condition did not arise in the changed kernel; in e10 and e6 it did, with the clips. *POOL's wait*: idle at most 0.60 us ahead of an add_output_bias; rests(4, 3) started at 71.03, 2.15 us behind its exponential, as laid out (70.8).
- **The signs.** All those for "right" came true on core 5, two of them (maxima(4), leads(6, 0)) only because this core was 1.9 us late. One for "wrong" came true as well: ACT's idle time in 60 to 100 us is 5.07, not below 4.83. It was a bad sign, since ACT enters that window with more of its work behind it and the window has idle time of later steps in it; a sign should be tied to a step, not to a clock time.

So the total came from a layout of all four new queues at once, and its two large terms fit the median core (-1.75 and -1.35 forecast, -2.0 and -1.6 measured). Two things in it are luck. The stall that it left in place went away, and the slowest core of the profiled execution was 1.9 us late for another reason, the transfers; in e12, with no late core, the profiled execution took 122.27 us. And the clock's 0.8 us stood in no term, while the stretch behind normalise(7) got as much longer in order. The terms are no edits of their own: a reader who had taken one for that would have made the kernel 1 to 2% slower. What stays open: which other steps of the middle part cost 1.4 and 1.2 us in the two stretches on top of the old first part (e2), what in the last part beyond normalise(7) matters, and what removed PE's stalls.

## What to carry to other kernels

In a kernel whose engines run fixed queues, an order is one object: price it by laying out all queues together, and when moving a step, move with it, on every other engine, whatever waits for what now comes later. A step put ahead of ready work is only free if its inputs are there; 2.01 us of waiting on DVE went with 3.07 on ACT and 2.73 on PE. And read the same step on all cores, and in several kernels, before explaining a stall of the slowest: the late masks were one core's, the stall of 1.40 us had a length of its own on each core, and came with the old order on most of them.

## What the runs showed of the hardware

- Eight cores run the same program, and in most executions one of them gets its inputs up to 2 us later than the median, not always the same one. Issues on SP's queue stretch. On core 5 of the changed kernel three in a row took 1.97, 1.60 and 2.52 us, and side_t was issued at 18.77 (16.23 on core 7) and then landed 8.0 us later, no slower than on other cores. In e8, core 0 (start, duration), one kind of issue:

```profile
13.18 3.77 SPq L327 DMA_DIRECT2D wo<-in_wo  x1
16.98 0.47 SPq L328 DMA_DIRECT2D wq<-in_wq  x1
```

  Issuing the masks and sides first (e8) did not change the lag.
- The clock. In before, e5, e9 and e10 most cores drop to the lower level near the end of the attention, in the changed kernel, e4, e8 and e12 none. Core 0 of e9 in two stretches, then core 6 of the changed kernel and core 3 of before (columns as in [rows 3], the clock third from the end):

```profile
96.00:100.00 4.00, 2.53 (x35) 1.41 (x32) 3.24 (x13) 2.97 (x5) 2.72 (x4) 1.00 0.00 0
100.00:104.00 4.00, 2.97 (x12) 1.80 (x12) 2.45 (x6) 1.97 (x5) 1.27 (x1) 0.76 0.02 4
94.00:98.00 4.00, 3.14 (x37) 1.79 (x38) 3.58 (x11) 2.87 (x7) 2.57 (x5) 1.00 0.00 0
96.00:100.00 4.00, 2.90 (x44) 1.67 (x44) 3.60 (x15) 2.69 (x6) 2.26 (x4) 1.00 0.01 2
100.00:104.00 4.00, 2.47 (x13) 1.57 (x14) 3.93 (x9) 3.64 (x8) 2.49 (x2) 1.00 0.00 0
```

  PE was idle for 1.47 of the 4 us ahead of the fall. On core 6 of the changed kernel, 94 to 98 us, it was idle 0.86 and the clock stayed. But core 3 of before was idle 1.10 us in 96 to 100 and 1.53 in 100 to 104 and kept its clock, so idle time in such a stretch does not decide it alone.
- The two clips of t_down took 2.62 us on core 4 of e10, beside products of POOL, and 1.29 on core 6 of before, where POOL's first product ended as they began (101.86) and the next began only during the second clip (102.75) and took 1.46 us in place of 1.27. That the one slows the other is read from the times; no run took POOL's product away.
